# A graph layer's counting products: 0/1 matrices of 128 columns instead of 125

**Profiler page.** One profiled execution on the slowest core, in us unless ns is written; L12 is line 12 of the kernel. 1 busy time (PEld: TensorE's weight loads), 2 busy tenths in 40 slices (PEclk: granted clock), 3 DMA queues, 4 the chain that ended last, 5 costly groups with the idle time before them and its releaser, 6 DMA issues.

```text
span 3257.4 us, 74397 instructions
## 1 busy us (share of the span) xinstructions
PE 2634.6 (81%) x20375; PEld 2372.9 (73%) x20376; DVE 1531.5 (47%) x4895; ACT 995.0 (31%) x2344; POOL 2320.3 (71%) x2390
## 2 busy tenths in 40 slices
PE   0889889889899898898966777677778787787887
PEld 0778778778788787787846677677777676687785
DVE  5644445445454554554533434344444444445444
ACT  5222223223233232332432222222222232333333
POOL 4577777777777776767617777777777777777772
PEclk9979788899798797897977777777777787888888
DMA  7233333333333333333324222222222222222221
GB/s 196 71 84 93 86 90 92 88 91 92 84 97 85 85 96 82 89 85 84 85 60 96 54 56 58 57 59 58 58 58 60 58 64 58 63 61 61 65 62 42
DMA packets 350922, 249.44 MB, mean 77 GB/s; under 512 B 226506, under 2 KB 312334, under 8 KB 350628
## 3 DMA queue, kind: packets, MB, share of 16 engines
q0 software_dynamic: 75232, 155.02, 17.4%
q1 hardware_dynamic: 254617, 70.47, 10.4%
q10 hardware_dynamic: 20779, 20.48, 2.1%
HBM read 226.51 MB, written 19.20 MB: 75 GB/s over the span
## 4 chain that ended last, share of the span: by engine, by line
PE 35%; POOL 35%; issue 16%; DVE 5%; DMA 3%; ACT 2%; DVEq 2%; SPq 1%; ACTq 1%; POOLq 1%
POOL rows L670 35%; PE ps_v L766 9%; PE ps_win L806 8%; PE ps_win L790 5%; PE ps_q L759 2%; PE ps_c L759 2%; PE ps_b L883 1%; PE ps_b L884 1%; PE ps_d L870 1%; PE ps_d L899 1%; ACT hr L1374 1%; PE ps_a L890 1%; DVEq L1192 1%; DMA rows<-x_table,idx 1%; PE ps_c L892 1%
## 5 line engine op out<-in xcount | busy, mean ns | idle before, releaser
L670 POOL DMA_INDIRECT rows<-h_table,idx x1156 | 1144.0, 990 | 465.5 <-issue 393.4
L670 POOL DMA_INDIRECT rows<-x_table,idx x1156 | 1148.9, 994 | 412.2 <-issue 403.4
L806 PE MATMUL ps_win<-onehot,rows 128*128 128x80 f32 x4624 | 756.8, 316 | 261.2 <-DMA rows<-x_table,idx 218.4
L806 PEld LDWEIGHTS ps_win<-onehot,rows 128*128 128x128 f32 x4624 | 674.8, 225 | 310.0 <-issue 151.0
L766 PE MATMUL ps_v<-hr,a_blk 125*128 125x128 f32 x4800 | 713.5, 319 | 0.0
L766 PEld LDWEIGHTS ps_v<-hr,a_blk 125*128 125x128 f32 x4800 | 696.3, 234 | 0.5
L1120 DVE SCALAR_TENSOR_TENSOR v_hot<-v_cur,lane 128x42 bf16<-128x42 f32 (+13 forms) x1180 | 436.2, 426 | 260.2 <-PE ps_q L759 249.1
L1396 ACT COPY a_blk<-ps_q 125x224 f32<-125x224 f32 (+5 forms) x504 | 223.4, 479 | 792.8 <-PE ps_q L759 731.1
L790 PE MATMUL ps_win<-onehot,attr 128*64 128x80 f32 x3128 | 317.1, 255 | 106.7 <-DVE onehot L1135 67.8
L790 PEld LDWEIGHTS ps_win<-onehot,attr 128*64 128x64 f32 x3128 | 263.1, 151 | 145.2 <-DVE onehot L1135 72.2
L759 PE MATMUL ps_q<-v_hot,lo_hot 128*125 128x28 bf16 (+5 forms) x3696 | 285.8, 221 | 89.2 <-ACT a_blk L1396 49.2
(11 more groups left out here) (193 smaller groups left out, 2085.0 us busy)
## 6 DMA issues: line engine op xcount, KB each, us to landing
attr<-in_edge_attr_dram SPq DMA_DIRECT2D x390, 128.0 KB
rows<-h_table,idx POOLq DMA_INDIRECT x1156
rows<-x_table,idx POOLq DMA_INDIRECT x1156
dst_in<-in_dst_dram SPq DMA_DIRECT2D x678, 2.0 KB
idx<-in_src_dram SPq DMA_DIRECT2D x576, 2.0 KB
x_table<-out_sb ACTq DMA_DIRECT2D x50, 125.0 KB
attr<-in_x_dram ACTq DMA_DIRECT2D x50, 125.0 KB
out_dram<-out_sb ACTq DMA_DIRECT2D x50, 125.0 KB
```

Of the source, the lines that this page charges most:

```text
L670: nc.gpsimd.indirect_dma_start(out=rows[0:parts, s, j, :], out_offset=None, in_=table[:, :], in_offset=bass.IndirectOffsetOnAxis(ap=idx[0: ...
L806: mm = nc.tensor.matmul(ps_win[r % 2][:, 0:WIN], rows[0:parts, rr, j, :], onehot[0:parts, r % 2, j, :], start=(j == 0), stop=(j == TILES - 1))
```

**Timings so far.**

| | before |
|---|---|
| median of 3 runs (lowest to highest) | 3257.64 us (3249.84 to 3262.75) |
| span of the profiled execution | 3257.4 us |
| TensorE matmul busy | 2634.6 us (81%) |
| TensorE weight load busy | 2372.9 us (73%) |
| GpSimd busy | 2320.3 us (71%) |
| VectorE busy | 1531.5 us (47%) |
| ScalarE busy | 995.0 us (31%) |
| chain that ended last | PE 35%, POOL 35%, issue 16%, DVE 5%, DMA 3% |

**Computes.**

```python
def _dmpnn_layer(x, src, dst, edge_attr, W_msg, Wih, Whh, bih, bhh):
    msg = jnp.concatenate([x[src], edge_attr], axis=-1) @ W_msg.T
    agg = jax.ops.segment_sum(msg, dst, num_segments=n_nodes)
    return _gru_cell(agg, x, Wih, Whh, bih, bhh)

h = jnp.maximum(_layernorm(x, axis=-1), 0.0)
x = x + _L0_gnn_ref(h, edge_index, edge_attr_64, ...)   # two such layers, 128 features
```

**Change tried.**

`lo_hot` gets 128 columns instead of 125. VectorE compares the low part with 128 lanes instead of 125, so the three new columns are all zero (low parts lie below 125), and the counting product writes 128 partitions of PSUM instead of 125. What reads the product still takes 125 partitions.

```diff
-        lo_hot = sb("lo_hot", [P, BT, QUART], BF16)
+        lo_hot = sb("lo_hot", [P, BT, P], BF16)
...
-                        mm = nc.tensor.matmul((ps_q, ps_c)[k % 2][0:QUART, own], lo_hot[:, t + j, :],
+                        mm = nc.tensor.matmul((ps_q, ps_c)[k % 2][:, own], lo_hot[:, t + j, :],
                                               v_hot[:, k % 2, own], start=True, stop=True)
...
                     nc.vector.tensor_tensor(
                         lo_hot[:, t:t + n, :],
-                        lane[:, 0:QUART].unsqueeze(1).to_broadcast([P, n, QUART]),
-                        block_cols(lo_t, it, t, n).unsqueeze(2).to_broadcast([P, n, QUART]), ALU.is_equal)
+                        lane[:, 0:P].unsqueeze(1).to_broadcast([P, n, P]),
+                        block_cols(lo_t, it, t, n).unsqueeze(2).to_broadcast([P, n, P]), ALU.is_equal)
```

**After the run.** New time over old: 0.9924, so faster.

| | before | after |
|---|---|---|
| median (lowest to highest) | 3259.84 us (3249.84 to 3262.75, 4 runs) | 3232.41 us (3227.28 to 3237.56, 4 runs) |
| span of the profiled execution | 3257.4 us | 3234.1 us |
| TensorE matmul busy | 2634.6 us | 2458.4 us |
| first layer, first to last gather issued | 1564.6 us | 1539.5 us |
| second layer, first to last gather issued | 1502.8 us | 1505.9 us |

The kernel is 27.4 us faster: ratio 0.9924, 95% interval 0.9907 to 0.994. TensorE is busy for 176.2 us less (2634.6 - 2458.4), so about a sixth of that reaches the time. The two profiled executions differ by 23.3 us; the runs of one kernel lie 10 to 13 us apart. In the kernel before, the gathers are issued from 72.8 to 1637.4 us and from 1695.7 to 3198.5 us.

What follows compares the result with a forecast made beforehand. GpSimd's gather stream, about 1500 us a layer, was taken as the bound; 20 us off for the first layer and 2 for the second gave 3236 us. Range: all waits plus a little of the layer's end gained, to 3259 us with its scatter.

Steps and rivals of the forecast that it cites:

- The size of the load's gain: Weight loads of the 5712 counting matmuls: at full 128 columns, say half the time, TensorE gets back 160 us over the kernel.
- That the gather stream hides most of it: GpSimd's 1156 serial gathers per layer, about 1.30 us each, take about 1500 us, nearly all of each layer, unchanged.
- That TensorE doesn't set the pace: Where the change acts, GpSimd's gathers set the pace; only GpSimd's waits for TensorE, 24.8 us late in layer one, can shorten time.
- The 20 us for the first layer: Between 1200 and 1600 us, an eighth of the span, faster loads give about 160/8 = 20 us.
- The 2 us for the second layer: Second layer's few waits of GpSimd for TensorE: 2 us taken off the time.
- The 24 columns more that VectorE writes in a pack of 8: VectorE's comparisons that make the matrices grow by 2.4% of 129 us, 3 us, off the path.

**Why the prediction was right, and which of its steps were too simple.**

**The main cause.** The gain comes from the weight loads of the counting products: with exactly 128 columns a bf16 load is faster. The spacing of these products in a burst fell from 56 to 25 ns, and TensorE, which the first layer's gathers had to wait for, was busy for 176.2 us less; 27.4 us of that reached the time, as the gathers hid most of the rest. With the pitch of 128 columns but 125 of them used, the kernel took 3258.71 us, as before; with 127 columns a load still took 140 ns against 96 with 128. Float32 loads show no such step: with 125 columns (line 870) the median is 194 ns, with 128 (line 806) 192. The Trainium skill, page "TensorE: Matmul & The Clock Gate", section "Weight-path perf modes — Fast Weight Load (FWL) and DoubleRow", says that the fast load is on when the number of weights is 128 and the type isn't FP32, and that it measured about 2x. The runs agree on both conditions, and the burst shows 2.2x (56 to 25 ns).

**The size of the load's gain** was taken as half the time, 160 us of TensorE's work over the kernel. TensorE's busy time fell by 176.2 us. The step held, a little short.

**That the gather stream hides most of it** held. GpSimd's 1156 gathers a layer at about 1.30 us each were put at 1500 us. With two thirds of the products with node rows left out, so that GpSimd hardly waited, the layers took 1522.9 us (22.8 of them one wait at the start) and 1499.6 us. With a quarter of the gathers left out, the change brought 128.7 us instead of 27.4.

**That TensorE doesn't set the pace** held in the second layer alone. In the first, with a quarter of the gathers left out, TensorE's side still needed 1519.0 us with 125 columns, as much as the gathers. Neither hid the other: the layer took 1564.6 us in the kernel before, some 42 us more than the gathers' own pace. The trace has each stream waiting for the other at another time: TensorE 38.9 us for gathered rows before 1000 us, GpSimd 30.7 us for TensorE's products from 1200 to 1600 us. The prediction read only GpSimd's side of this. In the chain of waits from 120 to 1600 us TensorE's three largest lines stood at 38.8% (14.6 + 13.6 + 10.6) beside 16.6% for the gathers, which had told it.

**The 20 us for the first layer** were what TensorE would save from 1200 to 1600 us, where GpSimd waited for it. GpSimd's waits for TensorE beyond its ordinary 0.30 us gaps fell by 21.4 us, from 24.8 to 3.4, so this term came out. That it did is partly luck: TensorE was behind from about 1000 us on, and from there to 1600 us its counting products were busy for 33 us less (80.1 to 47.2), more than all of these waits, so the waits and not the saving set the gain.

**Three terms were left out, and partly cancel.** GpSimd's waits for the source numbers, beyond the gaps, fell by 9.3 us in the first layer, from 11.0 to 1.7; their loads are issued in the order of TensorE's groups, so a late TensorE makes them late too. The wait before the layer's last four gathers, which the trace puts down to no engine, went from 11.6 to 8.2 us. Against that, the first layer's gathers became 8.9 us longer. Together the first layer gained 25.1 us where 20 were forecast.

**The 2 us for the second layer** didn't come: it took 1505.9 us after 1502.8. GpSimd's waits for TensorE fell by 1.3 us there (8.8 to 7.5) and its gathers became 4.0 us longer. TensorE only waited longer for the gathered rows, 274.6 us instead of 218.4.

**The 24 columns more that VectorE writes in a pack of 8** cost 2.2 us of its busy time (129.1 to 131.3) and nothing in the end, as forecast.

What stays open is why the gathers lengthened. Their sum over both layers was, in one profile each, 2292.9 us before, 2297.6 with the pitch alone, 2292.2 with 127 columns, 2305.8 after, but 2294.0 with two thirds of the products with node rows left out, where the fast loads were kept. With a quarter of the gathers left out it grew by 12.0 us from 125 to 128 columns. So it comes again in a second pair of kernels, but it doesn't go with the loads by themselves, and no run isolates it.

**What to carry to other kernels.**

Where a bf16 stationary operand is a few columns short of 128 and the products are small, padding it to the full 128 can make each load faster for almost nothing; read the spacing of a burst to see whether loads set its rate: then it is the same whatever the number of moving columns. Before counting such a gain, see by stage which stream would be late without it: the stage where two streams need the same time gains, the stage where another stream leads gains nothing. Two streams that each need about 1520 us can cost 1565 together, and freeing one of them brings back about that difference at most: the faster loads brought 25 us in the first layer here, leaving out two thirds of the products with node rows 42, leaving out a quarter of the gathers 46.

**What the runs showed of the hardware that wasn't expected.**

For narrow products the faster load gains more at the lower clock. Bursts of the first layer at half the full clock (1.2 GHz), kernel before, where TensorE had been idle for 3.79 us ahead of the group:

```profile
1255.04 1.63 PE L759 MATMUL ps_q<-v_hot,lo_hot 128*125 128x28 bf16 x14
1256.50 0.74 PE L759 MATMUL ps_c<-v_hot,lo_hot 128*125 128x70 bf16 x5
1260.21 1.00 PE L759 MATMUL ps_q<-v_hot,lo_hot 128*125 128x56 bf16 x8
1261.03 0.94 PE L759 MATMUL ps_c<-v_hot,lo_hot 128*125 128x42 bf16 x7
```

and after, behind 3.64 us of idle:

```profile
1249.99 0.63 PE L759 MATMUL ps_q<-v_hot,lo_hot 128*128 128x28 bf16 x14
1250.45 0.51 PE L759 MATMUL ps_c<-v_hot,lo_hot 128*128 128x70 bf16 x5
1253.94 0.58 PE L759 MATMUL ps_q<-v_hot,lo_hot 128*128 128x56 bf16 x8
1254.34 0.57 PE L759 MATMUL ps_c<-v_hot,lo_hot 128*128 128x42 bf16 x7
```

The granted clock in the first pair's stretches, kernel before and then after (length in us, TensorE busy, clock as a share of 2.4 GHz, DMA share, GB/s); it is 0.50 in the second pair's too:

```profile
1253.20:1257.00 3.80, 3.80 (x28) 0.50 0.13 35
```

```profile
1248.10:1250.80 2.70, 2.70 (x29) 0.50 0.23 53
```

From the start of the 14 to that of the 5 it is 1.46 us before and 0.46 after: 104 and 33 ns each, 3.2 times, against 2.2 times at the full clock (56 and 25 ns). With 56 moving columns the 8 products take 0.82 us before and 0.40 after, 102 and 50 ns each, 2.0 times. So with 125 columns in the load the spacing is the same for 28 and 56 moving columns, and the load sets it; with the fast load it grows with the moving columns, which then set it at this clock.

At the full clock the 125-column load takes about half as long (56 ns instead of 104). The 28-column product with the fast load gains less, 25 ns instead of 33, so there something else seems to set its 25 ns. What that is, no run shows.

Taking work from TensorE can also slow what is left: without two thirds of the products with node rows the mean granted clock was 0.75 instead of 0.83, and the mean duration of those kept rose from 319 to 372 ns.
